# Register loads for two tiles at once, and gate work and last-block states at other places in the order

### What is the reference?

```python
xn = layernorm(x)                            # x: (32, 256, 128) = 8192 tokens, fp32
q, k, v = xn @ Wq, xn @ Wk * SCALE, xn @ Wv  # 16 heads, DK = 4, DV = 8
log_gate = log_sigmoid(xn @ Wg1 @ Wg2) / 16
gate = silu(xn @ Wg + bg)
# gated linear attention, along each sequence of 256:
state = state * exp(log_gate)[..., None] + k[..., :, None] * v[..., None, :]
o = einsum('bhd,bhde->bhe', q, state)
s = (gate * head_norm(o)) @ Wo
# mixture of experts: best 2 of 8 per token
h = gelu(xn @ w1[e]); g = silu(sum_over_top2(weight * (h @ w2[e])))
out = x + s * g
```

### What was edited?

A table in SBUF now holds the two expert numbers of a unit side by side, and one load reads four registers for two units, at every other place. The addition of the gate's bias moves from place 7 of the step before to place 4 of its own step on GpSimd (place 2 on VectorE for the first blocks; for the last block from GpSimd to VectorE); its tanh moves from place 2 to 5 on ScalarE and its product from 3 to 6 on VectorE, ahead of the unit's own sum. For the last block the product moves from behind the loop to its last place, into another buffer. Behind the loop the second state of block FAR comes ahead of the decay sums, the pieces of the last block ahead of the first additions of x, block 1's `gate_back` goes to GpSimd and block 13's to VectorE, and a fifth PSUM bank takes held x.

```diff
@@ -218,12 +218,12 @@
         FAR = blocks - 2
-        OWN = (0, 1, FAR, FAR + 1)
+        OWN = (0, FAR - 1, FAR, FAR + 1)
         LEFT = tuple(b for b in range(blocks) if b not in OWN)
         def held(b):
-            return (misc_ps[b % 2] if b < 4 else (misc_ps[0], misc_ps[1], y_ps[1], state_ps)[b % 4])
+            return misc_ps[b % 2] if b < 4 else (misc_ps[0], misc_ps[1], y_ps[1], state_ps, h_ps[0])[(b - 4) % 5]
         BY_POOL = (1, 3)
@@ -311,6 +311,9 @@
         def q_of(b):
             return q_dec[:, :, :] if b + 1 < blocks else q_dec2
+        def gate_of(b):
+            return (gate[b % 2] if b + 1 < blocks else gate_t)[:, :, :]
+
         def o_of(b):
             return o[:, :, :] if b + 1 < blocks else o2
@@ -329,7 +332,7 @@
             wait(eng, o_n_done, m + 1)
             wait(eng, gate_done, m + 1)
             wait(eng, go_turned, m)
-            eng.tensor_tensor(go[:, :, :], o_n[:, :, :], gate[m % 2][:, :, :], ALU.mult).then_inc(go_done, 1)
+            eng.tensor_tensor(go[:, :, :], o_n[:, :, :], gate_of(m), ALU.mult).then_inc(go_done, 1)
         def gate_back(eng, b, done):
             eng.wait_ge(block_in[b], 16 * 3)
@@ -445,20 +448,18 @@
                     u = units(k, e, -5)
                     if u is not None:
                         send_back(u)
+                    if LENT < k and e == (4 if k < FAR else 0):
+                        add_bias(pool, k)
                     if LENT <= k - 1 < blocks and e < 2:
                         outer(pool, k - 1, 2 + e)
                     if LENT <= k - 1 < FAR - 1 and e == 7:
                         gate_out(pool, k - 1)
-                    if k == FAR and e == 6:
-                        add_bias(pool, k + 1)
                     if LENT <= k < blocks and e == 6:
                         key_decay(pool, k)
                         query_decay(pool, k)
                         outer(pool, k, 0)
                     if LENT <= k < blocks and e == 7:
                         outer(pool, k, 1)
-                    if LENT <= k < FAR and e == 7:
-                        add_bias(pool, k + 1)
             outer(pool, FAR, 2)
@@ -469,13 +470,12 @@
             query_decay(pool, FAR + 1)
             for i in range(TILES):
                 outer(pool, FAR + 1, i)
-            for b in LEFT[:4]:
-                gate_back(pool, b, gated_pool)
+            gate_back(pool, LEFT[0], gated_pool)
             gate_out(pool, FAR)
-            for b in LEFT[4:-2]:
+            for b in LEFT[1:7]:
                 gate_back(pool, b, gated_pool)
             gate_out(pool, FAR + 1)
-            for b in LEFT[-2:]:
+            for b in LEFT[7:]:
                 gate_back(pool, b, gated_pool)
         @block.scalar
@@ -606,10 +606,12 @@
                         keep_attn(k - 2, misc_ps[1])
                     if k == 1 and e == 0:
                         gate_tanh(0)
-                    if 1 <= k and e == 2:
+                    if k == FAR and e == 2:
                         gate_tanh(k)
                     if e in PROJ_SLOTS:
                         copy_proj(k + 1, PROJ_SLOTS.index(e))
+                    if 1 <= k < FAR and e == 5:
+                        gate_tanh(k)
                     if e == 6:
                         if k == FAR:
                             gate_tanh(k + 1)
@@ -647,13 +649,14 @@
                 step(k)
             def hold(b):
-                if b < 4:
-                    wait(act, summed, b - 1)
-                    wait(act, cross_added, FAR + 1 if b == 1 else 0)
-                else:
-                    wait(act, cross_added, FAR + 2 if b == 6 else 0)
-                    wait(act, qs_done, 4 * blocks if b == 7 else 0)
-                    wait(act, summed, {4: 3, 5: 4}.get(b, b - 3) if b not in (6, 7) else 0)
+                if b == 1:
+                    act.wait_ge(cross_added, FAR + 1)
+                elif b == 6:
+                    act.wait_ge(cross_added, FAR + 2)
+                elif b in (7, 8):
+                    act.wait_ge(qs_done, 4 * blocks)
+                elif b >= 2:
+                    act.wait_ge(summed, b - 1 if b < 6 else b - 4)
                 act.activation(held(b)[:, :].rearrange("p (t d) -> p t d", d=P), xs[:, TILES * b:TILES * b + TILES, :],
                                ACT.Copy).then_inc(x_held, 1)
@@ -663,23 +666,22 @@
             wait(act, e_done, 3 * blocks)
             hold(0)
             keep_go(FAR - 1, turn_ps)
-            keep_attn(FAR - 1, h_ps[1])
             squares(FAR)
-            hold(1)
             turned_query(FAR + 1, y_ps[1])
             head_ln(FAR)
             head_rstd(FAR)
+            keep_attn(FAR - 1, h_ps[1])
+            hold(1)
+            keep_go(FAR, turn_ps)
+            squares(FAR + 1)
             hold(2)
             hold(3)
-            keep_go(FAR, turn_ps)
-            squares(FAR + 1)
-            hold(4)
             head_ln(FAR + 1)
             head_rstd(FAR + 1)
-            for b in range(5, 10):
+            for b in range(4, 9):
                 hold(b)
             keep_go(FAR + 1, turn_ps)
-            for b in range(10, blocks):
+            for b in range(9, blocks):
                 hold(b)
         @block.vector
@@ -865,9 +867,9 @@
                                          op0=ALU.mult, op1=ALU.add).then_inc(experts_known, 1)
                 dve.wait_ge(experts_turned, 1)
                 dve.tensor_copy(row_at[:, :], route_ps[0:1, 3 * P:4 * P])
-                dve.tensor_copy(expert_at[0:1, 0:P], route_ps[0:1, P:2 * P])
-                dve.tensor_scalar(expert_at[0:1, P:2 * P], route_ps[0:1, 2 * P:3 * P], float(P), None,
-                                  ALU.add).then_inc(table_done, 1)
+                both = expert_at[0:1, :].rearrange("p (u i) -> p u i", i=2)
+                dve.tensor_copy(both[:, :, 0], route_ps[0:1, P:2 * P])
+                dve.tensor_scalar(both[:, :, 1], route_ps[0:1, 2 * P:3 * P], float(P), None, ALU.add).then_inc(table_done, 1)
             def log_gate(b):
                 wait(dve, kg_ln_done, b + 1)
@@ -920,8 +922,8 @@
             def gate_silu(b):
                 wait(dve, bg_added, b + 1)
                 wait(dve, gate_t_done, b + 1)
-                wait(dve, go_done, b - 1)
-                dve.scalar_tensor_tensor(out=gate[b % 2][:, :, :], in0=gate_t[:, :, :], scalar=1.0, in1=proj[b % 2][:, :, CO:CO + P],
+                wait(dve, go_done, b - 1 if b + 1 < blocks else 0)
+                dve.scalar_tensor_tensor(out=gate_of(b), in0=gate_t[:, :, :], scalar=1.0, in1=proj[b % 2][:, :, CO:CO + P],
                                          op0=ALU.add, op1=ALU.mult).then_inc(gate_done, 1)
             def gated(b):
@@ -1025,15 +1027,17 @@
                     u = units(k, e, 3)
                     if u is not None and u % 2 == 0:
                         keep_slots(u // 2)
+                    if 1 <= k < FAR and e == 6:
+                        negative_abs(k + 1)
+                        gate_silu(k)
                     if units(k, e, -2) is not None:
                         add_second(units(k, e, -2))
                     u = units(k, e, -4)
                     if u is not None and (u % 2 == 1 or u == SLOTS - 1):
                         silu_of(u // 2)
-                    if 1 <= k < FAR and e == 6:
-                        negative_abs(k + 1)
                     if k == FAR and e == 5:
                         negative_abs(k + 1)
+                        add_bias(dve, k + 1)
                     if 1 <= k and e == 5:
                         head_var(k - 1)
                     if lent(k - 1) and e < 2:
@@ -1050,9 +1054,11 @@
                         log_gate(k)
                     if k == 1 and e == 0:
                         gate_silu(0)
-                    if 1 <= k <= LENT and e == 0:
+                    if k == 0 and e == 0:
+                        add_bias(dve, 0)
+                    if 1 <= k <= LENT and e == 2:
                         add_bias(dve, k)
-                    if 1 <= k and e == 3:
+                    if k == FAR and e == 3:
                         gate_silu(k)
                     if lent(k) and e == 6:
                         key_decay(dve, k)
@@ -1060,9 +1066,8 @@
                         outer(dve, k, 0)
                     if lent(k) and e == 7:
                         outer(dve, k, 1)
-                    if k == 0 and e == 7:
-                        add_bias(dve, 0)
                     if k == FAR and e == 7:
+                        gate_silu(k + 1)
                         log_gate(k + 1)
                     if 1 <= k and e == 7:
                         gated(k - 1)
@@ -1075,23 +1080,20 @@
                 read_state(FAR, i, late_state[i % 2])
                 sum_keys(FAR, i)
             add_cross(FAR, misc_ps[1])
-            gate_silu(FAR + 1)
-            add_back(0)
             head_var(FAR)
             past_of(FAR + 1, y_ps[1])
-            add_back(1)
             gated(FAR)
```

(31 more changed lines are left out.)

### What does the profiler show before the change?

The page is one execution under the profiler, slowest core; times in us unless marked ns, Lnnn a source line. Parts: engine busy times, 40 slices in busy tenths (PEclk is TensorE's granted clock), DMA queues, the critical chain, the costliest instruction groups (busy, mean ns, idle before and its releaser), DMA issues.

```text
span 494.3 us, 11449 instructions
## 1 busy us (share of the span) xinstructions
PE 364.4 (74%) x2909; PEld 272.8 (55%) x2909; DVE 350.1 (71%) x807; ACT 277.3 (56%) x608; POOL 306.1 (62%) x340
## 2 busy tenths in 40 slices
PE   0534245565789898989898989899898989875542
PEld 0423122222458676777777776777776767753222
DVE  7986878587676767768584858575767677474995
ACT  1565164424467656675758485747666665744342
POOL 5618877777062838475656648384838474667971
PEclk9999999586999999999999999999999999995875
DMA  5976111233210110212111111111011211011847
GB/s 148 262 210 111 44 44 55 83 114 113 54 33 23 29 50 28 56 31 56 31 53 34 52 33 50 39 41 51 28 56 29 56 28 33 18 34 56 294 124 216
DMA packets 49931, 35.82 MB, mean 72 GB/s; under 512 B 6681, under 2 KB 45345, under 8 KB 49873
## 3 DMA queue, kind: packets, MB, share of 16 engines
q1 hardware_dynamic: 44912, 24.83, 18.4%
q0 software_dynamic: 4960, 10.27, 6.7%
HBM read 16.93 MB, written 18.14 MB: 71 GB/s over the span
## 4 chain that ended last, share of the span: by engine, by line
PE 53%; DVE 15%; issue 14%; POOL 8%; ACT 7%; SPq 1%; DMA 1%; DVEq 0%; POOLq 0%; ACTq 0%
PE y_ps L1239 15%; PE state_ps L1169 10%; PE h_ps L1229 4%; POOL slots L419 3%; PE h_ps L1231 3%; PE h_ps L1230 3%; DVE qs L899 2%; PE misc_ps L1205 2%; PE misc_ps L1107 2%; ACT row L487 2%; PE misc_ps L1265 2%; PE misc_ps L1109 1%; PE misc_ps L1108 1%; PE turn_ps L1212 1%; PE misc_ps L1178 1%
## 5 line engine op out<-in xcount | busy, mean ns | idle before, releaser
L439 POOL DMA_INDIRECT mixed<-silu,slot x91 | 91.9, 1010 | 101.5 <-DVE silu L969 88.5
L1239 PE MATMUL y_ps<-w_sb,h_act 128*128 x728 | 102.7, 284 | 20.6 <-ACT h_act L566 9.5
L1239 PEld LDWEIGHTS y_ps<-w_sb,h_act 128*128 128x128 f32 x728 | 88.4, 191 | 28.0 <-issue 27.5
L959 DVE SCALAR_TENSOR_TENSOR mix<-y_ps,slot,ya 128x128 f32<-128x128 f32 x91 | 31.8, 349 | 76.0 <-ACT ya L571 75.8
L419 POOL DMA_INDIRECT slots<-row,place_u x64 | 64.5, 1007 | 30.8 <-issue 19.0
L1169 PE MATMUL state_ps<-kv,tri 128*128 128x512 f32 x120 | 68.2, 652 | 13.3 <-DVE qs L899 11.6
L566 ACT ACTIVATE h_act<-h_ps 128x512 f32<-128x512 f32 x91 | 54.4, 598 | 31.9 <-PE h_ps L1231 30.2
L506 ACT ACTIVATE proj<-misc_ps 128x448 f32<-128x448 f32 x64 | 34.5, 540 | 58.7 <-PE misc_ps L1109 58.7
L1229 PE MATMUL h_ps<-slot_t,w_hi 128*128 128x128 f16 x364 | 66.0, 219 | 1.5 <-issue 1.0
L1230 PE MATMUL h_ps<-slot_t,w_hi 128*128 128x128 f16 x364 | 65.9, 219 | 0.0
L1231 PE MATMUL h_ps<-slot_t,w_lo 128*128 128x128 f16 x364 | 65.9, 219 | 0.0
(11 more groups left out here) (269 smaller groups left out, 801.8 us busy)
## 6 DMA issues: line engine op xcount, KB each, us to landing
slot<-slots SPq DMA_DIRECT2D x91, 65.5 KB, 1.8
xs<-in_L_attn_inputs_dram SPq DMA_DIRECT2D x32, 128.0 KB, 2.7
out_dram<-xs SPq DMA_DIRECT2D x32, 128.0 KB, 2.0
slots<-pad SPq DMA_DIRECT2D x55, 65.5 KB
back<-mixed SPq DMA_DIRECT2D x7, 256.0 KB, 2.9
mixed<-silu,slot POOLq DMA_INDIRECT x91, 2.3
w_raw<-in_L_ffn_w_dram SPq DMA_DIRECT2D x1, 1024.0 KB, 7.4
w_sb<-in_L_ffn_w_dram SPq DMA_DIRECT2D x2, 512.0 KB, 9.1
```

Of the source, the lines that this page charges most:

```text
L439: pool.indirect_dma_start(mixed[:, :], bass.IndirectOffsetOnAxis(slot[u % RING][:, TOKEN:TOKEN + 1].bitcast(U32), 0), silu[u // 2 % SILU][ ...
L1239: m = pe.matmul(y_ps[u % 2][:, i * P:(i + 1) * P], h_act[u % 3][:, (2 * i + f) * P:(2 * i + f + 1) * P], w2_sb[f][:, bass.ds(experts[u][i] ...
```

### How long did it take before?

| | before |
|---|---|
| median of 3 runs | 499.41 us |
| the profiled execution's own time | 496.19 us |
| its span | 494.3 us |
| TensorE matmul busy | 364.4 us (74%) |
| VectorE busy | 350.1 us (71%) |
| ScalarE busy | 277.3 us (56%) |
| GpSimd busy | 306.1 us (62%) |
| mean granted TensorE clock | 0.941 |
| chain that ended last | PE 53%, DVE 15%, issue 14%, POOL 8%, ACT 7% |

### What was predicted before the run?

TensorE was taken to bound the loop, VectorE the part behind it. Gains of 4 + 3 + 2.5 + 1.5 + 3 = 14 us, less 2 us for overlaps, gave 12 us: 487.4 us, range 481 to 494 us.

### Faster or slower?

The kernel now needs 5.5% less time.

The kernel takes 470.71 us (median of 4 runs, 470.11 to 471.46) against 499.14 us before: the ratio is 0.9445, with a 95% interval of 0.9402 to 0.9489. I had forecast 487.4 us with a range of 481 to 494 us. The direction was right and the size far off: 28.4 us came where 12 were expected.

The account below looks back on a forecast made before the run.

Parts of the forecast that it names:

- the held product: Loop, places 7 and 0: moving the bias to place 4 ends VectorE's silu product about 1.2 us earlier; gain about 4 us.
- the register loads: Loop, TensorE: of 27.5 us of gaps before the second product's weights, only 3 us counted as gain.
- The tanh and the product cost nothing: Loop: the moved tanh and gate product go into gaps of their engines, at no cost.
- the forecast of 7 us, less 2 us of overlap: Behind the loop: gains of 2.5, 1.5 and 3 us; the 2 us for overlaps was taken from the whole 14 us.
- The two waits that I had counted at 2.5 and 1.5 us: Behind the loop: ScalarE's 2.70 us wait for the last block's bias, VectorE's 1.98 us wait for the second state.
- The 3 us for the products ahead of the last block's reads: Behind the loop: products of 1.55 and 1.32 us with their sums no longer precede those reads; 3 us counted.
- The strongest rival: TensorE's queue: four-register load costs more than two singles, adding 0.2 us for 46 loads; later stores run out: 501 us.

### Why the prediction missed the size

**The main cause.** Two limits stood side by side in every step of the loop, and the change took both away. One is TensorE's own queue: 182 single register loads with checks, 471 ns each, many of them right ahead of the second product. The other is a chain outside of it: GpSimd adds the bias as the last of three pieces of work in a row, VectorE's product for silu is held until they are over, and the read of states that TensorE waits for stands behind it. A step took 26.37 us with both. With the cheap loads alone it took 25.87 us, with the gate work and the bias at their new places alone 26.37 us, and with both 24.39 us: single gains of 0.50 and 0.00 us, together 1.98 us. That is 19.8 of the 26.1 us between the two profiled spans in ten steps alone. In whole times, the cheap loads alone gave 7.1 us and the moves alone 5.5 us. Their sum, 12.6 us, is near the 12 us that I forecast, but by luck, since its parts are not mine (the moves gave nothing in the steps); the other 15.8 us came only with both.

**The step that failed: the two terms for the loop, 4 us for the held product and 3 us for the register loads, each read from the waits of the kernel before, and then added.** Both mechanisms are real. In the sum the loop stood with 7 us where about 22 came (the marks of the fourteenth step are 21.9 us apart).

For the held product I took 4 us, because TensorE waited only 4.2 us for VectorE's read of states. That row says by how much the chain was later than TensorE's queue, not what the chain costs: with the loads made cheap, the same wait rose to 14.2 us.

For the loads I took 3 us out of the 27.5 us of gaps ahead of the second product's weights, since most were to lie where ScalarE switches tables. That was mis-sized already by the rows of the kernel before. TensorE's matmuls themselves, not only the weight loads, waited there (140 to 440 us; waiter, releaser, total us, times, longest; line 1239 is the second product, "issue" is a wait for nothing but the engine's own queue):

```profile
PE y_ps L1239 <- ACT h_act L566: 9.5, 9, 1.2
PE y_ps L1239 <- issue: 8.9, 22, 0.6
...
PE y_ps L1239 <- DVE mix L959: 2.2, 2, 1.1
```

One gap a step, 11.7 us in eleven, lay behind the table switch, and 9.3 us of waiting for the gelu remain after the change. The other two a step, 8.9 us, had nothing to wait for but the queue, and they are gone. So these rows gave 8.9 + 4.2 = 13.1 us for the two terms where I had 7. What came beyond that shows only when both limits are gone.

**The held product was the right mechanism, and each limit is worth much only once the other is gone.** With everything else of the change in place, the cheap loads took the kernel from 493.51 to 470.71 us and a step from 26.37 to 24.39 us, 1.98 us. For the bias the same comparison gives 1.22 us. With everything of the change but the bias, which GpSimd again added at place 7 of the step before, the kernel took 485.44 us and a step 25.61 us, 1.22 us more than with the change. With the cheap loads and the bias moved, and nothing else, the step was 24.65 us, 1.22 us less than with the cheap loads alone. The two agree. In both of these kernels with the bias at its old place, the product took 3.1 us and TensorE waited about 1.25 us for the read behind it; in both with the bias moved away, the product took 1.8 to 1.9 us and there was no such wait. All four have cheap loads.

**The size of the hold depends on the rest.** I had said that the product would end 1.2 us earlier. From its duration one would say 0.3 us (2.15 before, 1.83 after). Neither duration can be compared by itself: with cheaper loads TensorE reaches the point earlier, and the product then begins while GpSimd is still at the first piece of its run, not at the second. At equal loads it is 3.06 against 1.88 us, and that is the 1.2 us.

**"The tanh and the product cost nothing" was an error in the good direction.** The pieces moved beside the bias gave 0.26 us a step: 25.61 against 25.87 us with the bias at its old place, 24.39 against 24.65 us with it moved. From one of ScalarE's two table loads to the other it is 3.44 us in the kernels with these pieces at their old places (before, cheap loads, no checks, bias moved alone) and 3.18 to 3.19 us in the three with the new ones. In between, ScalarE needs VectorE's input to the exponentials (`negative_abs` in the code). At its old place, behind the unit's sum, VectorE ended it at 264.37 us, and ScalarE took it up at 264.41 us, 2.41 us after the start of its table load. In the change it is made ahead of the sum, 2.8 us before ScalarE takes it up, and that comes 2.13 us after the start of the load. TensorE's wait for the gelu behind the exponentials fell with it, from 11.6 us to 9.3 us in eleven steps (cheap loads and the bias moved against the whole change). So the trace points to this piece, not to the tanh or the gate's product; no run moved it alone.

**New places for the loads were no gain by themselves.** With four single loads in a row at the new places the kernel took 520.76 us. What the change gained in the queue is the shorter loads. Leaving out the checks alone, at the old places, already gave as much as the load of four registers while the gate work stood at its old places (490.65 us, with the same step of 25.87 us). Whether it would have been enough beside the moved bias, too, was not tried.

**Behind the loop the forecast of 7 us, less 2 us of overlap, came out roughly, and its parts did not.** With the moves alone, where the step did not change, the kernel took 5.5 us less in the medians and 2.7 us less in the traces between the last mark and the end. Most of that difference is that the profiled execution of the kernel before was itself 3 us below its median; where its other executions spend these 3 us no trace shows. The two waits that I had counted at 2.5 and 1.5 us shrank by 1.6 us (2.70 to 1.09) and 0.9 us (1.98 to 1.12), and the decay sums, now behind a state, let the last exponentials wait 5.99 us. The 3 us for the products ahead of the last block's reads were not measured by themselves. What I had not seen there is the product for the last block's gate: with cheap loads and that product still behind the loop, it took 7.36 us in the profiled execution (7.29 us with the bias moved too) instead of 1.37 us, held behind seven pieces of GpSimd, and the change takes it out of their way.

**The strongest rival did not come.** I had feared that the load of four registers costs more than two single ones and eats the gains. It is 332 ns against 302 ns for one, and behind 46 of them the gaps ahead of the first product lie where TensorE waits for ScalarE's gelu anyway. What bounds the step now is TensorE's work with that one wait, 0.8 to 0.9 us a step.

### What carries over to other kernels?

A wait in a profile says by how much one limit is ahead of the next, not what it costs. Where a busy engine shows small gaps of two kinds in the same stretch of a repeated step, treat them as limits of their own: price each with the other taken away, and do not add what each seems to give. Here either fix alone gave 0.50 us a step or nothing, and both gave 1.98 us. Before a gap in front of weight loads is written off, look whether the matmuls behind it idle too, and for what. Look in the queue of the busy engine for register loads and checks, count them by their own durations, and load several registers at once.

### What did the runs show of the hardware?

VectorE's products for silu, the log gate and the last block's gate, each of two SBUF tiles, were held when they began while GpSimd worked, and often for more than the piece that GpSimd was at. The product for silu at the turn of a step (0.41 us elsewhere) ended 0.28 to 0.30 us after the last of a run of one to three pieces of GpSimd without a pause between them, in all eleven steps of all eight traces: for example 273.63 against 273.35 us before, 274.92 against 274.63 with the cheap loads, 262.14 against 261.85 after, 272.28 against 271.99 with the moves alone, 270.56 against 270.27 with the bias put back and 267.57 against 267.28 us with the bias moved alone. So another piece on GpSimd at such a place costs nearly its whole time: the bias of 1.28 us made this product 1.2 us and the step 1.22 us longer. The longest case is the last block's gate product, 7.36 us across seven pieces.

It is no general rule, though. The product for the log gate was held across two pieces 13 times in these traces and 14 times ended between two pieces of a run, and the last block's gate product ended so 3 times of 5. GpSimd's next piece was then longer, 1.51 in place of 1.07 us beside the gate product. What decides between the two is open. VectorE's reads of states, with one input in PSUM, kept their 0.67 to 0.69 us also beside GpSimd's pieces: 0.69 us at 271.07 us in the kernel after, inside the bias of 1.28 us at 270.86 us.

The Trainium skill, on the page "SBUF — State Buffer", in the section "SBUF: two separate sides", says that VectorE and GpSimd share a pair of ports as an exclusive lock, which a VectorE operation with two SBUF inputs needs too, and that the holder keeps it for its whole instruction. The traces agree that such an operation is held and does not share. The holding went beyond one instruction: across three of GpSimd's in a row, 3.06 us in place of 0.41. Where a product was let in between two pieces, the holding was as the Trainium skill says.

Reading registers on TensorE's queue has a price of its own, and hardly one by the register: 302 ns for one, 332 ns for four. With single checked loads in lumps of four (1.9 us) TensorE idled up to 1.2 us.
